# Order of GpSimd's staging copies and the image softmax in a decoupled cross-attention kernel

## The edit

In GpSimd's list of a window the centring and the two additions behind the exponential (ip_exp_half, ipsum) are put in front of ip_stage, the context columns and x's residue. No operation is added or dropped, and all waits stay with their operations.

```diff
--- before.py
+++ after.py
@@ -579,6 +579,17 @@
                     wait(pool, s_vst, b)
                     wait(pool, s_main, NPAIR * (b - 1))
                     v_columns(p)
+                if has(w, lag=2):
+
+                    wait(pool, s_ipmax, b - 1)
+                    pool.tensor_tensor(centred[:, :, :], fused[:, :, :],
+                                       ipmax[:, :].unsqueeze(2).broadcast_to([S, H, NIP]), ALU.subtract).then_inc(s_centred, 1)
+                if has(w, lag=2):
+
+                    wait(pool, s_ipexp, b - 1)
+                    pool.tensor_tensor(ip_exp_half[:, :, :], ip_exp[:, :, 0:2], ip_exp[:, :, 2:4], ALU.add).then_inc(s_ipsum, 1)
+                    wait(pool, s_ipsum, 2 * (b - 2) + 1)
+                    pool.tensor_tensor(ipsum[:, :], ip_exp_half[:, :, 0], ip_exp_half[:, :, 1], ALU.add).then_inc(s_ipsum, 1)
                 if has(w, lag=1):
 
                     wait(pool, s_max, G * b)
@@ -590,19 +601,8 @@
                     wait(pool, s_v_mm, b - 1)
                     pool.tensor_copy(ctxT_sb[p][:, :, T:TOK],
                                      ipunitT[:, :, bass.ds((b + 2) * NIP, NIP)]).then_inc(s_ipcol, 1)
-                if has(w, lag=2):
-
-                    wait(pool, s_ipmax, b - 1)
-                    pool.tensor_tensor(centred[:, :, :], fused[:, :, :],
-                                       ipmax[:, :].unsqueeze(2).broadcast_to([S, H, NIP]), ALU.subtract).then_inc(s_centred, 1)
                 for m in splits(w):
                     xq_residue(m)
-                if has(w, lag=2):
-
-                    wait(pool, s_ipexp, b - 1)
-                    pool.tensor_tensor(ip_exp_half[:, :, :], ip_exp[:, :, 0:2], ip_exp[:, :, 2:4], ALU.add).then_inc(s_ipsum, 1)
-                    wait(pool, s_ipsum, 2 * (b - 2) + 1)
-                    pool.tensor_tensor(ipsum[:, :], ip_exp_half[:, :, 0], ip_exp_half[:, :, 1], ALU.add).then_inc(s_ipsum, 1)
                 if w + 2 < OLD:
 
                     wait(pool, s_vst, b + 1)
```

## The program it belongs to

```python
q, k_t, v_t = heads(x @ W_q), heads(text @ W_k), heads(text @ W_v)
probs_t  = softmax(q k_t / sqrt(8))            # 128 x 124 for each head
text_out = probs_t v_t
qsem     = l2norm(probs_t @ text)
sem      = qsem . l2norm(image)                # 4 for each query and head
fused    = q k_ip / sqrt(8) + 0.5 * sem
probs_ip = softmax(fused) * spatial_mask       # over the 4 image tokens
out      = (text_out + probs_ip v_ip) @ W_out + b_out + x
```

## Baseline

| what | value |
|---|---|
| median of 3 runs | 213.9 us (213.51 to 215.6) |
| the profiled execution's own time | 213.54 us |
| span of its profile | 211.7 us |
| TensorE matmul busy | 200.3 us, 95% of the span |
| VectorE busy | 182.2 us, 86% |
| ScalarE busy | 171.8 us, 81% |
| GpSimd busy | 159.6 us, 75% |
| granted TensorE clock | 1.0 over the run |

### Profiler output for the unedited kernel

How to read it: one execution, slowest core, us unless ns; L and a number is a source line. 1 busy time by engine, 2 the same in 40 slices (tenths; PEclk the granted TensorE clock), 3 DMA queues, 4 the chain that set the end, 5 groups by cost and what they waited for, 6 DMA issues and landing times.

```text
span 211.7 us, 6123 instructions
## 1 busy us (share of the span) xinstructions
PE 200.3 (95%) x1541; PEld 185.6 (88%) x1541; DVE 182.2 (86%) x1139; ACT 171.8 (81%) x563; POOL 159.6 (75%) x268
## 2 busy tenths in 40 slices
PE   8897999999899999999999999999999999997984
PEld 8776989989799998999899998899898989896972
DVE  4646788899988999899999999898998899989793
ACT  2639989899789888989789888989888898987721
POOL 6138516449897998969896989879798969898770
PEclk9999999999999999999999999999999999999999
DMA  5746357859688876989697868788786958550101
GB/s 139 172 142 155 76 156 151 233 102 261 144 244 212 218 200 141 255 214 257 139 263 183 230 178 206 207 195 228 149 240 146 265 131 241 111 163 2 46 5 46
DMA packets 48557, 36.25 MB, mean 171 GB/s; under 512 B 7857, under 2 KB 42250, under 8 KB 48522
## 3 DMA queue, kind: packets, MB, share of 16 engines
q1 hardware_dynamic: 47882, 35.43, 65.9%
q10 hardware_dynamic: 640, 0.43, 0.8%
HBM read 14.75 MB, written 5.37 MB: 95 GB/s over the span
## 4 chain that ended last, share of the span: by engine, by line
POOL 40%; PE 29%; issue 11%; ACT 11%; DVE 6%; POOLq 0%; ACTq 0%; DVEq 0%
POOL rnorm L625 15%; POOL ip_prod L374 6%; PE probsT_ps L1170 4%; ACT probs L789 4%; POOL ip_half L379 4%; PE main_ps L1188 4%; PE main_ps L1190 4%; PE pa L1067 4%; PE score_ps L1216 3%; ACT probsT L737 2%; PE main_ps L1072 2%; PE pb L1258 2%; POOL text L575 2%; PE pb L1159 2%; DVE junk L912 2%
## 5 line engine op out<-in xcount | busy, mean ns | idle before, releaser
L789 ACT ACTIVATE probs<-score_ps,negmax 128x124 f32<-128x124 f32 x320 | 90.1, 375 | 2.6 <-DVE negmax L963 2.5
L912 DVE CUSTOM_DVE_ANT_0 junk<-main_ps,probs 128x124 f32<-128x124 f32 x320 | 78.2, 281 | 7.6 <-PE main_ps L1190 5.8
L1188 PE MATMUL main_ps<-main_rhs,probsT 124*128 124x137 f32 x320 | 65.9, 287 | 0.8 <-DVE small L914 0.6
L1190 PE MATMUL main_ps<-main_rhs,probsT 124*128 124x137 f32 x320 | 63.3, 279 | 0.0
L737 ACT ACTIVATE probsT<-probsT_ps 124x512 f32<-124x512 f32 x80 | 48.3, 603 | 12.4 <-PE probsT_ps L1170 12.0
L625 POOL TENSOR_TENSOR rnorm<-clamped,exponent 128x20 f32<-128x20 f32 x15 | 53.2, 3545 | 1.5 <-DVE clamped L897 1.5
L963 DVE TENSOR_REDUCE negmax<-score_ps 128x4 f32<-128x496 f32 x80 | 53.1, 664 | 0.0
L1188 PEld LDWEIGHTS main_ps<-main_rhs,probsT 124*128 124x128 f32 x320 | 48.6, 190 | 3.4 <-issue 2.0
L1190 PEld LDWEIGHTS main_ps<-main_rhs,probsT 124*128 124x128 f32 x320 | 48.8, 188 | 0.0
L1170 PE MATMUL probsT_ps<-ident_sb,probs 128*124 128x128 f32 x320 | 47.9, 272 | 0.0
L1170 PEld LDWEIGHTS probsT_ps<-ident_sb,probs 128*124 128x124 f32 x320 | 39.5, 138 | 6.5
(11 more groups left out here) (177 smaller groups left out, 298.3 us busy)
## 6 DMA issues: line engine op xcount, KB each, us to landing
main_rhs<-g_stage SPq DMA_DIRECT2D x16, 660.0 KB, 4.4
k_diag<-k_stack SPq DMA_DIRECT2D x60, 80.0 KB, 2.6
vrep<-vip_d SPq DMA_DIRECT2D x13, 320.0 KB, 4.2
q_d<-qT_split SPq DMA_DIRECT2D x12, 320.0 KB, 4.9
q_stack<-q_d SPq DMA_DIRECT2D x12, 320.0 KB, 3.7
ctxT_sb<-ctxT SPq DMA_DIRECT2D x16, 124.0 KB, 3.9
xq_sb<-xq SPq DMA_DIRECT2D x6, 256.0 KB, 4.5
xn_sb<-xn SPq DMA_DIRECT2D x15, 80.0 KB, 3.5
```

Source lines behind the costliest of these rows:

```text
L789: last = act.activation(probs[p][:, h, :], score_ps[(p * G + g) % 2][:, j * TOK:j * TOK + T], ACT.Exp, bias=negmax[p][:, h:h + 1])
L912: dve.tensor_tensor_reduce(junk[:, 2 * r + a, :], u, probs[wb][:, h, :], 1.0, 0.0, ALU.mult, ALU.add, norm2[wb][:, h:h + 1])
L1188: pe.matmul(main_ps[r][:, 0:MAIN], probsT[mp][:, 2 * r, :], blk[:, RW - MAIN:RW], start=True, stop=True)
L1190: pe.matmul(main_ps[r][:, MAIN:2 * MAIN], probsT[mp][:, 2 * r + 1, :], blk[:, 0:MAIN], start=True, stop=True).then_inc(s_main, 1)
```

## Forecast, written ahead of the run

A ring through GpSimd, ScalarE, TensorE and VectorE was taken to set the pace. Eight ScalarE stalls times 0.54 us bound the gain at 4.3 us; some comes back, 3.0 us likely, giving 210.9 us, from 208.9 to 213.9 us.

## On the chip

New time over old: 0.988, so faster.

The kernel took 211.74 us (median of 12 runs, 211.15 to 213.35) against 214.07 us before (12 runs of the same sittings). The ratio is 0.988, with a 95% interval of 0.985 to 0.991: faster by 1.2%. The profiled execution has a span of 209.4 us (211.7 before).

The account below looks back on a forecast made before the run.

Parts of the forecast that it names:

- The main cause: In ScalarE's in-order list: it stands idle for GpSimd's centred scores, 5.8 us in all, 8 times of 14 windows.
- Each stall shrinks by 0.54 us: Before ScalarE's ip_exp: centring without staging and context columns in front comes 0.54 us sooner, less than the 0.73 us stall.
- Eight stalls give all of it, at most 4.3 us: Over 14 windows: eight ScalarE stalls times 0.54 us bound the gain at 4.3 us.
- A part of it will come back as waits between TensorE, ScalarE and VectorE: Between these engines: some of the 4.3 us returns as waits, leaving 3.0 us as likely.
- The allowance of 1.3 us: What the forecast let come back as waits between engines: bound 4.3 us, gain taken as likely 3.0 us.
- The wait for the exponential that lies open in return costs 0.74 us a time, about the residue: In GpSimd's list: the wait for ip_exp, mean 0.74 us, about equals the 0.72 us residue, so GpSimd's round stays as long.
- The moved copies make nobody wait: Staging and context copies on GpSimd: read a good part of a window later, so no new wait expected.
- The strongest way to the slower side: GpSimd's open ip_exp wait delays power function and next centring about 0.4 us in seven windows: 216.7 us; slower by over 1%: 0.08.

## Review

### Why the prediction was right, and which term was off

The forecast was 210.9 us, a gain of 3.0 us; the gain was 2.3 us (214.07 to 211.74), inside the range.

The main cause is the one forecast: ScalarE stood in its list in front of the exponential of the centred image scores, because GpSimd staged the image scores and copied the context columns first. With the centring ahead of them, and nothing else moved, the kernel took 211.93 us (0.987 of before), as with the whole change within the intervals; with the two sums moved ahead of x's residue, and nothing else, it took 213.7 us (0.998, no difference). ScalarE's wait for the centred scores fell from 5.8 to 3.1 us, and the time fell by nearly as much.

What was off is the size of the gain for each stall. Point by point:

- *Each stall shrinks by 0.54 us, the span from the start of the staging to the start of the centring.* This step failed in size: in four of the odd windows the stall shrank by 0.41 us (0.73 to 0.32 in three of them). In those three the staging's 0.45 us were its usual 0.32 and 0.13 us more, and those 0.13 us belong to the moment, not to the operation. VectorE's sum of the two attention outputs (attn_out) starts a few hundredths of a microsecond ahead of what GpSimd does then, and both read two operands from SBUF. When the centring stood there, the centring took 0.45 us and not 0.32, and ScalarE had that much less of the gain. In the fourth window (the stall of 1.07 us, now 0.66) attn_out falls beside the value columns in both kernels, the staging took 0.32 us, and the span from its start to the centring was 0.41 us from the outset (55.01 to 55.42 us).
- *Eight stalls give all of it, at most 4.3 us.* Also too much. Three stalls were shorter than 0.54 us to begin with: that of 0.47 us went whole, those of 0.29 and 0.48 us shrank by 0.08 and 0.26 us. The last window's, of 1.32 us, shrank by 0.28 us. What held these three back was not tried. Over the eight windows 2.7 us went.
- *A part of it will come back as waits between TensorE, ScalarE and VectorE.* There was little to see of that: ScalarE's wait for the transposes was 12.0 us and is 12.1, VectorE's for the scores 9.8 and is 8.4. The allowance of 1.3 us made up for most of what the term had too much, so the number was nearer than the reason for it, and that is luck. The profiled execution of after reached the exponential of window 2, the first with a centring, 0.31 us later than that of before, 0.13 us of it already present at the power function before; 2.7 less 0.3 us is near the 2.3 us measured. What made that start later was not tried; in another execution of the same kernel it came another 0.65 us later (44.53 against 43.88 us), so the 0.3 us can be chance.
- *The wait for the exponential that lies open in return costs 0.74 us a time, about the residue.* The mean was wrong to use: it held one wait of 3.94 us, in window 2. The others are 0.38 us, but for one of 0.59 after the change. GpSimd's two waits together fell from 18.5 to 15.3 us, but their size does not set the time: with the centring alone moved, the wait for the reciprocal was longer than before (12.6 us against 11.1), and the gain was the same.
- *The moved copies make nobody wait.* Right: no engine waits for ip_stage or for the moved context columns in the profile after.
- *The strongest way to the slower side: VectorE reaches its reciprocal no sooner, and the open wait pushes the power function later, to 216.7 us.* It did not come: in the window at 80 us the reciprocal started at 79.87 us (80.21 before) and the power function at 81.04 us (81.18).

Why filling GpSimd's wait for the reciprocal gave nothing can be read in VectorE's list of the window at 80 us. The kernel before (start us, us, what):

```profile
80.21 0.28 DVE L932 RECIPROCAL rip<-ipsum 128x20 f32<-128x20 f32 x1
80.40 0.12 DVE L893 SCALAR_TENSOR_TENSOR guard<-small 128x20 f32<-128x20 f32 x1
...
80.62 0.12 DVE L897 TENSOR_TENSOR clamped<-norm,guard 128x20 f32<-128x20 f32 x1
```

and the one with the sums alone moved:

```profile
79.97 0.27 DVE L932 RECIPROCAL rip<-ipsum 128x20 f32<-128x20 f32 x1
80.16 0.48 DVE L893 SCALAR_TENSOR_TENSOR guard<-small 128x20 f32<-128x20 f32 x1
...
80.75 0.11 DVE L897 TENSOR_TENSOR clamped<-norm,guard 128x20 f32<-128x20 f32 x1
```

The reciprocal comes 0.24 us sooner, but the residue now runs on GpSimd (79.86 to 80.59 us) when VectorE wants its next operation, which takes 0.48 us in place of 0.12, and the last of the four ends later than before. On GpSimd the residue fills what had been its wait (0.39 us there), while the wait for the exponential opens (0.38 us): its power function starts at 81.13 us, against 81.18.

The lever wasn't used up. With the centring in front of the value columns too, the kernel took 210.22 us beside 211.87 us for the one after the change, and ScalarE's wait for it was 0.3 us in all, although TensorE had 60% of the chain of the kernel after. How much of that 1.65 us is due to the wait for the exponential, which the value columns fill there, is open.

### What to carry to other kernels

In a list that runs in order, put first what another engine stands waiting for in the middle of its own list, and size the gain from that engine's idle time before the row, window by window, not from the waits of the engine whose list is changed: here GpSimd's wait for the reciprocal rose from 11.1 to 12.6 us in a kernel that was 2.3 us faster, and fell to 9.7 us in one that was no faster, while some 3 us less of ScalarE's wait for the centring, with nothing else moved, bought 2.3 us. Before a duration is booked as a saving, compare the same operation in other windows; if it is longer where another engine's operation runs beside it, the surplus may stay behind for whatever takes its place. A mean of waits that holds one outlier is not a price.

### What the runs showed of the hardware

Where their operations overlap, sometimes GpSimd's takes longer and sometimes VectorE's, mostly the one that starts second. In the windows told above VectorE's attn_out started ahead, and the GpSimd operation beside it took longer, whichever it was. In the kernel before, on VectorE and GpSimd (a line of each engine's timeline):

```profile
101.30 0.32 DVE L987 TENSOR_TENSOR attn_out<-ip_out,text 128x160 f32<-128x160 f32 x1
```

with ip_stage at 101.35 for 0.45 us; in the kernel after:

```profile
100.75 0.32 DVE L987 TENSOR_TENSOR attn_out<-ip_out,text 128x160 f32<-128x160 f32 x1
```

with the centring at 100.81 for 0.45 us; and with the centring moved in front of the value columns too, attn_out at 100.93 us and beside it the value columns:

```profile
100.99 0.43 POOL L525 TENSOR_TENSOR main_rhs<-v_stage,one 124x80 f32<-124x80 f32 x1
```

Without attn_out beside them these take 0.31 to 0.33 us: before, ip_stage took 0.32 us at 66.18 us, with attn_out only at 66.79; with the centring alone moved, the centring took 0.45 us at 77.99 us, beside attn_out (77.94), and 0.32 us in the next odd window at 100.77 us, where attn_out came only at 101.97 us. Where GpSimd started ahead, it was VectorE that took longer: guard took 0.48 us beside the residue, 0.12 without it. One window does not fit: before, the value columns started at 54.51 us, 0.05 us ahead of attn_out (54.56), and it was they that took longer (0.55 us); starts so close in the records do not tell who loses.

The Trainium skill's page "SBUF — State Buffer", section "Who interferes with whom", says that a VectorE instruction with two SBUF inputs contends with a GpSimd instruction that reads SBUF; its section "Summary: rules for kernel authors" says that the second one to issue is fully blocked until the first is done. The traces agree in who loses but for that one window; the loss in the records is less than the overlap in them, 0.13 us where attn_out and the centring overlap by 0.26 us (100.81 to 101.07). No run was made to take the overlap away; that it is the cause is read from the three placements and from the windows in which attn_out came later.
